# Feature state kept per head group on column and row tiles, with a third PSUM bank for the scores

## The chip, the cores and the metric

The kernel runs on one core of a Trainium2 chip. The metric is the device time of one execution in microseconds, as the median of several runs. TensorE (PE in the profile, PEld for its weight loads) multiplies; VectorE is DVE, ScalarE is ACT, GpSimd is POOL, SyncE is SP.

## What is computed

The input `x` is 16 x 512 tokens of 128 features. It is normalized, and two blocks are added to it: a causal attention whose weights are squared scores, and a second block of softmax attention followed by a layer of eight experts. The change touches the first block alone:

```python
q = rope(rmsnorm(split(x @ Wq.T + bq)))       # 16 heads of 8
k = rope(rmsnorm(split(x @ Wk.T + bk)))
v = split(x @ Wv.T + bv)
scores = einsum('bqhd,bkhd->bhqk', q, k)
pattern = square(scores / 8) * causal
z = einsum('bhqk,bkhd->bqhd', pattern, v)
return x + z @ Wo.T
```

Everything is fp32.

## The kernel before

The kernel has two stages. The first (to about 200 us) does the normalization and the softmax attention and stores its results to memory. The second takes one sequence of 512 tokens as a batch, 16 of them, in four tiles (c = 0 to 3) of 128 tokens, and does the squared attention and the experts. Each engine has a fixed order of work, written out in `pe_body`, `act_body`, `pool_body` and `dve_body`. A prime in a name (`qkv'0`) or the batch `n` marks work for the batch after the current one: while a batch's attention and experts run, the next one's inputs, `qkv`, root mean squares (`sq`, `ms`, `rr`), rope (`t1`, `t2`, `qr`) and gates are made. Semaphores carry all dependences, one for each kind of result.

The squared attention of a tile has two halves. Within the tile, `pe_scores` multiplies keys and queries for a group of four heads (block n = 4c + g) into a bank of `S_BANKS`, in 32x32 pieces of the TensorE array; ScalarE squares the bank into `pat` (`act_square`), GpSimd masks it (`pool_mask`), and `pe_values` multiplies it with the values into `B_Z`, in pieces of 128x32, one for each group of four heads. From all earlier tiles comes a state: the square of an 8-long dot product is a dot product of features, of which five offsets times eight are kept per head, 40 for a head, 640 in all. VectorE makes the features of keys (`fk`) and queries (`fq`), `pe_fq` transposes `fq` in five blocks of 128, ScalarE copies them out (`act_fqT`), `pe_state` accumulates features times values in five blocks of 128x128 (640 features by the 128 columns of all 16 heads), VectorE multiplies the sum with `featw`, which is zero where feature and column belong to different heads (`dve_state`), and `pe_values` adds state times features for tiles 1 to 3. The state's sums lie in two PSUM banks, `ST_A` (four blocks) and `ST_B` (the fifth).

PSUM has eight banks: two for the scores, three (`G_BANKS`) that all other products take in turn by the list `TURNS`, two for the state and `B_Z`. A product waits until what lay in its bank three turns before has been moved. Of the turns, `y0a` to `y3b` are the expert products (`pe_expert`, two halves for each tile), `q'` and `k'` turn the next batch's `qr`, `y1T'` turns the next batch's input of the experts. A block of scores n waits for the square of block n-2 (the semaphore `pat` at n-1), which used the same bank.

At the start, `dve_tables` fills `b1pad` and `rope`, and `dve_experts` copies the products of `pe_experts` to `mexp`. Between the stages VectorE clears the score banks, since the pieces above the diagonal are never written.

Of the kernel before, what the change touches and what calls it, by code (L numbers as in the profile page):

```python
# [13 lines left out]
P = 128  # L14
D = 128
# [8 lines left out]
FB = HA * OFF * DA // P  # L24
E, FF = 8, 512
# [82 lines left out]
def build(nc, t):  # L108
# [4 lines left out]
    with ctx:  # L113
# [25 lines left out]
        featw = loaded["featw"]  # L139
        jmask = loaded["jmask"]  # L140
# [23 lines left out]
def program(nc, block, prep, soft, squared):  # L164
# [185 lines left out]
    def _(dve):  # L350
# [57 lines left out]
def preparation(nc, t, bank, m):  # L408
# [99 lines left out]
    def tables_in(eng):  # L508

        eng.wait_ge(rope_ready, 3 * TT)  # L510
        eng.wait_ge(m_read, E)
        eng.wait_ge(cpad_ready, TT)
# [434 lines left out]
def squared_attention_and_experts(nc, t, bank, m):  # L947
# [7 lines left out]
    ident, wqkvT, woT, mexp, cpad, wg, bqkv, ln, rope, featw, jmask = (  # L955
        m[k] for k in ("ident", "wqkvT", "woT", "mexp", "cpad", "wg", "bqkv", "ln", "rope", "featw", "jmask"))
# [12 lines left out]
    state = [sb(f"state{i}", [P, FB, D]) for i in two]  # L969
# [7 lines left out]

    sq = sb("sq", [P, TT, H2, DA])
# [6 lines left out]
    qd = [sb(f"qd{i}", [P, TT, H2, DA + OFF - 1]) for i in two]  # L985
# [26 lines left out]
    S_BANKS, G_BANKS, ST_A, ST_B, B_Z = bank[0:2], bank[2:5], bank[5], bank[6], bank[7]  # L1012
# [12 lines left out]
        fk=TT - 1, fq=TT - 1, fqT=2 * (TT - 1), st_full=TT - 1, state=2 * (TT - 1),  # L1025
# [98 lines left out]
    def pe_scores(b, c, half):  # L1124

        pe.wait_ge(s["qm"].sem, s["qm"].by(b))
        pe.wait_ge(s["kT"].sem, s["kT"].by(b))
        for k in two:
            g = 2 * half + k
            n = c * GA + g  # L1130
            if n >= 2:
                pe.wait_ge(s["pat"].sem, s["pat"].by(b, n - 1))
            else:
                pe.wait_ge(s["pat"].sem, s["pat"].by(b.prev()))
            rows = slice(32 * g, 32 * g + 32)
            to = S_BANKS[k][:].rearrange("p (j q) -> p j q", j=GA)
            for r in range(P // ST):
                a = ST * r
                last = nc.tensor.matmul(to[a:a + ST, :, a:P], kT[b.parity][rows, c * P + a:c * P + a + ST],  # L1139
                                        qm[b.parity][rows, :, c * P + a:(c + 1) * P], start=True, stop=True, skip_group_check=True)  # L1140
            last.then_inc(s["s_full"].sem, 1)

    def pe_fq(b, c, turns):

        pe.wait_ge(s["fq"].sem, s["fq"].by(b, c))
        for k in range(FB):
            turn = turns[k // 4]
            if k % 4 == 0:
                pe.wait_ge(turn.prior.sem, turn.moved)
                to = turn.to  # L1150
            last = nc.tensor.transpose(to[:, k % 4 * P:(k % 4 + 1) * P], fq[(c + 1) % 2][:].rearrange("p h o i -> p (h o i)")[:, k * P:(k + 1) * P], ident[:])  # L1151
            if k in (3, FB - 1):
                last.then_inc(passed, 1)

    def pe_state(b, c):

        pe.wait_ge(s["fk"].sem, s["fk"].by(b, c + 1))
        if c == 0:
            pe.wait_ge(s["state"].sem, s["state"].by(b.prev()))
        else:  # L1160
            pe.wait_ge(s["state"].sem, s["state"].by(b, 2 * c))
# [7 lines left out]
    def pe_values(b, c):  # L1169
# [3 lines left out]
        else:  # L1173
            pe.wait_ge(s["z"].sem, s["z"].by(b, c))
            pe.wait_ge(s["fqT"].sem, s["fqT"].by(b, 2 * c))
            pe.wait_ge(s["state"].sem, s["state"].by(b, 2 * c))
# [172 lines left out]
    def act_square(b, c, half):  # L1349
        for k in two:  # L1350
# [7 lines left out]
            nc.scalar.activation(pat[c % 2][:, g * GA:(g + 1) * GA, :].rearrange("p j q -> p (j q)"), S_BANKS[k][:],  # L1358
# [168 lines left out]
    def dve_zero_scores():  # L1527

        for i in two:
            nc.vector.memset(S_BANKS[i][:], 0.0).then_inc(scores_zero, 1)  # L1530

    def scores_zeroed(eng):
        eng.wait_ge(scores_zero, 2)
# [66 lines left out]
    def dve_state(b, c):  # L1600
# [290 lines left out]
```

## Time and profile before

| | |
|---|---|
| median of 3 runs | 922.21 us (921.58 to 922.53) |
| the profiled execution | 919.14 us |
| its span, first to last instruction | 917.3 us |
| busy, TensorE matmul | 793.7 us (87%) |
| busy, VectorE | 707.5 us (77%) |
| busy, GpSimd | 502.2 us (55%) |
| busy, ScalarE | 433.9 us (47%) |
| mean granted TensorE clock | 0.931 |

Busy time is the union of an engine's instructions. The chain of waits is followed back from the last instruction: each step leads to what released it, or to the instruction before it on its engine.

### The profile page before, as it was taken

The numbers are of one execution on the slowest core, as the hardware profiler recorded it, in microseconds if no ns is written. First come the engines' busy times: TensorE is split into PE (matmuls) and PEld (weight loads), VectorE is DVE, ScalarE is ACT, GpSimd is POOL, SyncE is SP. The second block draws the span as 40 slices with busy tenths as digits, with TensorE's granted clock in tenths as the row PEclk, the third lists the DMA queues.
The fourth block names the chain that finished last, engine by engine and source line by source line (L and its number), as shares of the span: only waits on it lengthen the run. The fifth ranks groups of instructions, "written<-read, shape, count | busy, mean of one in ns | idle before, by whom it ended". The sixth has DMA issues, their size and how long they took to land.

```text
span 917.3 us, 22134 instructions
## 1 busy us (share of the span) xinstructions
PE 793.7 (87%) x8130; PEld 499.2 (54%) x8130; DVE 707.5 (77%) x1817; ACT 433.9 (47%) x929; POOL 502.2 (55%) x666
## 2 busy tenths in 40 slices
PE   3787888794989898989989998989898989889895
PEld 1655665572555565545555555555555545555553
DVE  1488888876597877788888888787877788888785
ACT  3388888833344343434443434444443444443441
POOL 4146667555356564647464655556564546473642
PEclk9799999995899997999999999999997999999998
DMA  9212223212001010101101010101010101000000
GB/s 271 70 50 80 70 74 93 75 51 69 1 14 36 13 37 13 36 13 36 28 21 48 9 40 13 35 13 36 13 37 12 36 13 36 22 26 25 2 14 12
DMA packets 42203, 36.49 MB, mean 40 GB/s; under 512 B 1744, under 2 KB 34544, under 8 KB 42096
## 3 DMA queue, kind: packets, MB, share of 16 engines
q1 hardware_dynamic: 40320, 29.37, 11.4%
q10 hardware_dynamic: 1776, 5.70, 2.0%
q8 instruction: 66, 1.08, 0.5%
q14 instruction: 41, 0.34, 0.1%
HBM read 22.48 MB, written 12.58 MB: 38 GB/s over the span
## 4 chain that ended last, share of the span: by engine, by line
PE 59%; POOL 13%; issue 9%; DVE 9%; ACT 8%; DMA 0%; POOLq 0%; DVEq 0%; ACTq 0%
PE bank L1236 11%; PE bank L1139 10%; POOL t L1468 6%; PE bank L1113 6%; PE bank L1184 5%; PE bank L1164 4%; PE bank L1178 4%; POOL pat L1444 3%; PE bank L1151 2%; DVE acc L1663 2%; DVE ms L1547 2%; PE bank L1194 2%; PE bank L1244 2%; ACT kTm L708 2%; DVE pT L869 2%
## 5 line engine op out<-in xcount | busy, mean ns | idle before, releaser
L1444 POOL TENSOR_SCALAR_AFFINE_SELECT pat<-pat 128x512 f32<-128x512 f32 x256 | 219.7, 884 | 233.6 <-ACT pat L1358 228.1
L1358 ACT ACTIVATE pat<-bank 128x512 f32<-128x512 f32 x256 | 138.9, 593 | 176.0 <-PE bank L1139 173.5
L1663 DVE SCALAR_TENSOR_TENSOR acc<-bank,w,acc 128x128 f32<-128x128 f32 x448 | 156.9, 350 | 27.8 <-PE bank L1236 14.1
L1236 PE MATMUL bank<-mexp,y1T 128*128 128x512 f32 x256 | 158.4, 704 | 8.3 <-DVE acc L1663 8.3
L1139 PE MATMUL bank<-qm,b_kT 32*32 32x512 f32 (+3 forms) x2048 | 145.4, 447 | 13.7 <-ACT pat L1358 12.0
L1236 PEld LDWEIGHTS bank<-mexp,y1T 128*128 128x128 f32 x256 | 43.3, 206 | 73.9 <-issue 42.7
L1376 ACT ACTIVATE zT<-bank 128x128 f32<-128x128 f32 x64 | 17.8, 278 | 131.4 <-PE bank L1184 131.4
L1178 PEld LDWEIGHTS bank<-fqT,state 128*128 128x128 f32 x480 | 64.4, 199 | 28.0 <-issue 27.9
L1184 PE MATMUL bank<-pat,vm 128*32 128x128 f32 x2048 | 70.0, 278 | 0.0
L1164 PEld LDWEIGHTS bank<-qkv,fk 128*128 128x128 f32 x480 | 61.6, 200 | 7.7 <-issue 7.7
L1164 PE MATMUL bank<-qkv,fk 128*128 128x128 f32 x480 | 64.3, 283 | 0.0
L1178 PE MATMUL bank<-fqT,state 128*128 128x128 f32 x480 | 63.2, 280 | 0.0
L1184 PEld LDWEIGHTS bank<-pat,vm 128*32 128x32 f32 x2048 | 52.6, 110 | 18.8 <-issue 12.9
L1121 PE MATMUL bank<-pack_early,qr 128*128 128x128 f32 x128 | 28.6, 366 | 37.8 <-DVE qr L1567 37.8
L1139 PEld LDWEIGHTS bank<-qm,b_kT 32*32 32x32 f32 x2048 | 25.6, 103 | 61.1 <-issue 51.4
L1468 POOL TENSOR_TENSOR t<-qn,rope 128x256 f32<-128x256 f32 x64 | 58.3, 941 | 0.0
L1113 PE MATMUL bank<-pack_weights,b_xT 128*128 128x384 f32 x128 | 54.0, 524 | 0.0
L675 PE MATMUL bank<-pack_early,oT 128*128 128x128 f32 x128 | 30.6, 327 | 25.1 <-ACT oT L723 25.1
L1542 DVE TENSOR_TENSOR qkv<-bank,pack_wide 128x384 f32<-128x384 f32 x64 | 34.0, 550 | 22.0 <-PE bank L1113 22.0
L1121 PEld LDWEIGHTS bank<-pack_early,qr 128*128 128x128 f32 x128 | 20.4, 188 | 54.5 <-DVE qr L1567 27.6
L1582 DVE TENSOR_TENSOR fq<-qd 128x640 f32<-128x640 f32 x48 | 46.5, 969 | 0.0
L869 DVE STREAM_TRANSPOSE pT<-pr 32x512 f32<-32x512 f32 x64 | 44.8, 701 | 1.5
(147 smaller groups left out, 1513.5 us busy)
## 6 DMA issues: line engine op xcount, KB each, us to landing
xs<-x_dram SPq DMA_DIRECT2D x16, 256.0 KB
xn_scratch<-xn SPq DMA_DIRECT2D x16, 256.0 KB
y_scratch<-y SPq DMA_DIRECT2D x16, 256.0 KB
b_xs<-x_dram SPq DMA_DIRECT2D x16, 256.0 KB, 3.3
b_xn<-xn_scratch SPq DMA_DIRECT2D x16, 256.0 KB, 3.6
b_y<-y_scratch SPq DMA_DIRECT2D x16, 256.0 KB, 2.8
out_dram<-outs SPq DMA_DIRECT2D x16, 256.0 KB, 2.5
w1T<-w1T_dram ACTq DMA_DIRECT2D x4, 512.0 KB, 11.7
```

The costliest lines, as they stand in the source:

```text
L869: nc.vector.transpose(pT[r, :, r], pr[r, :, :]).then_inc(s["pT"].sem, 1)
L1113: nc.tensor.matmul(to[:, 0:3 * D], xT[:, c * P:(c + 1) * P], wqkvT[:], start=True, stop=True).then_inc(passed, 1)
L1121: last = nc.tensor.transpose(to[:, c * P:(c + 1) * P], qr[:, c, which * D:(which + 1) * D], ident[:])
L1139: last = nc.tensor.matmul(to[a:a + ST, :, a:P], kT[b.parity][rows, c * P + a:c * P + a + ST], qm[b.parity][rows, :, c * P + a:(c + 1) * P] ...
L1164: last = nc.tensor.matmul(to, fk[c % 2][:].rearrange("p h o i -> p (h o i)")[:, k * P:(k + 1) * P], qkv[b.parity][:, c, 2 * D:3 * D], star ...
L1178: nc.tensor.matmul(B_Z[:, 0:P], state[(c - 1) % 2][:, k, :], fqT[(c + 1) % 2][:, k, :], start=(k == 0), stop=False, skip_group_check=True)
L1184: last = nc.tensor.matmul(B_Z[32 * g:32 * g + 32, 0:P], vm[b.parity][:, c, g * GA + j, :], pat[c % 2][:, g * GA + j, :], start=(c == 0 and ...
L1236: nc.tensor.matmul(to[:], y1T[b.parity][:, c * P:(c + 1) * P], mexp[:, half * 512:(half + 1) * 512], start=True, stop=True)\
L1358: nc.scalar.activation(pat[c % 2][:, g * GA:(g + 1) * GA, :].rearrange("p j q -> p (j q)"), S_BANKS[k][:], ACT.Square, scale=1.0 / DA).the ...
L1444: nc.gpsimd.affine_select(out=heads, in_=heads, compare_op=ALU.is_ge, fill=zero, base=0, pattern=[[0, GA], [1, P]], channel_multiplier=-1) ...
L1468: nc.gpsimd.tensor_tensor(t1[:, c], qn[:, c], rope[:, 0, c, :].unsqueeze(1).broadcast_to([P, H2, DA]), ALU.mult).then_inc(s["t1"].sem, 1)
L1663: nc.vector.scalar_tensor_tensor(out=acc[e % 2][:, c, :], in0=src[:, k * D:(k + 1) * D], scalar=w[b.parity][:, c, e:e + 1], in1=prior, op0 ...
```

## The change

The state is kept for four groups of four heads, each with its own 32 columns. `pe_fq` transposes the first 128 of the 160 features of each group into a bank, and the last 32 of each by a matmul with the identity into the four quarters of the rows of another. `pe_state` makes four products of 128 features by the group's own 32 columns, and four of the last 32 features by 32 columns, all in one bank (`B_ST`, 160 columns). VectorE multiplies it with `headw`, made at the start by five copies, in one instruction. `pe_values` takes the state in four 128x32 products and four 32x32 ones. The bank that `ST_B` had becomes the third of `S_BANKS`; block n of the scores uses bank (16 x batch + n) mod 3 and waits for the square of block n-3. One of the three banks is cleared later than the others. A buffer (`qd1`) is placed earlier in SBUF.

```diff
+        headw = sb("headw", [P, OFF, 32])
...
-        squared.dve_zero_scores()
+        squared.dve_zero_scores((0, 1))
         prep.tables_in(dve)
         soft.norm_stats1(s15)
         soft.gain(s14, dve)
+        squared.dve_zero_scores((2,))
         squared.dve_qn(b0)
...
+        featw, headw = m["featw"], m["headw"]
+        nc.vector.tensor_copy(headw[:, 0:GA, :], featw[:, 0, 0:32].unsqueeze(1).broadcast_to([P, GA, 32])).then_inc(rope_ready, 1)
+        for g in range(GA):
+            r = slice(32 * g, 32 * g + 32)
+            nc.vector.tensor_copy(headw[r, GA, :], featw[r, g + 1, r]).then_inc(rope_ready, 1)
...
-    state = [sb(f"state{i}", [P, FB, D]) for i in two]
+    state = [sb(f"state{i}", [P, OFF, 32]) for i in two]
...
-    S_BANKS, G_BANKS, ST_A, ST_B, B_Z = bank[0:2], bank[2:5], bank[5], bank[6], bank[7]
+    S_BANKS, G_BANKS, B_ST, B_Z = (bank[0], bank[1], bank[6]), bank[2:5], bank[5], bank[7]
...
-            if n >= 2:
-                pe.wait_ge(s["pat"].sem, s["pat"].by(b, n - 1))
+            if n >= 3:
+                pe.wait_ge(s["pat"].sem, s["pat"].by(b, n - 2))
             else:
-                pe.wait_ge(s["pat"].sem, s["pat"].by(b.prev()))
+                pe.wait_ge(s["pat"].sem, s["pat"].by(b.prev(), HA - 2 + n))
             rows = slice(32 * g, 32 * g + 32)
-            to = S_BANKS[k][:].rearrange("p (j q) -> p j q", j=GA)
+            to = S_BANKS[(HA * b.number + n) % 3][:].rearrange("p (j q) -> p j q", j=GA)
...
-            last = nc.tensor.transpose(to[:, k % 4 * P:(k % 4 + 1) * P], fq[(c + 1) % 2][:].rearrange("p h o i -> p (h o i)")[:, k * P:(k + 1) * P], ident[:])
+            if k < GA:
+                last = nc.tensor.transpose(to[:, k * P:(k + 1) * P], src[:, k, 0:P], ident[:])
+            else:
+                for g in range(GA):
+                    last = nc.tensor.matmul(to[32 * g:32 * g + 32, 0:P], src[:, g, P:FG], ident[:], start=True, stop=True)
...
-        for k in range(FB):
-            to = ST_A[:, k * P:(k + 1) * P] if k < 4 else ST_B[:, 0:P]
-            last = nc.tensor.matmul(to, fk[c % 2][:].rearrange("p h o i -> p (h o i)")[:, k * P:(k + 1) * P],
-                                    qkv[b.parity][:, c, 2 * D:3 * D], start=(c == 0 and k in (0, 4)), stop=(c == TT - 2),
+        src = fk[c % 2][:].rearrange("p h o i -> p (h o i)")
+        for g in range(GA):
+            nc.tensor.matmul(B_ST[:, 32 * g:32 * g + 32], src[:, FG * g:FG * g + P], qkv[b.parity][:, c, 2 * D + 32 * g:2 * D + 32 * g + 32],
+                             start=(c == 0 and g == 0), stop=(c == TT - 2), skip_group_check=True)
+        for g in range(GA):
+            last = nc.tensor.matmul(B_ST[32 * g:32 * g + 32, P:FG], src[:, FG * g + P:FG * (g + 1)],
+                                    qkv[b.parity][:, c, 2 * D + 32 * g:2 * D + 32 * g + 32], start=False, stop=(c == TT - 2),
                                     skip_group_check=True)
...
-            for k in range(FB):
-                nc.tensor.matmul(B_Z[:, 0:P], state[(c - 1) % 2][:, k, :], fqT[(c + 1) % 2][:, k, :], start=(k == 0), stop=False,
+            by_head, turned = state[(c - 1) % 2], fqT[(c + 1) % 2]
+            for g in range(GA):
+                nc.tensor.matmul(B_Z[32 * g:32 * g + 32, 0:P], by_head[:, g, :], turned[:, g, :], start=True, stop=False,
                                  skip_group_check=True)
+            for g in range(GA):
+                r = slice(32 * g, 32 * g + 32)
+                nc.tensor.matmul(B_Z[r, 0:P], by_head[r, GA, :], turned[r, GA, :], start=False, stop=False, skip_group_check=True)
...
-        nc.vector.tensor_tensor(state[c % 2][:, 0:4, :], ST_A[:].rearrange("p (k d) -> p k d", k=4), featw[:, 0:4, :], ALU.mult)\
+        nc.vector.tensor_tensor(state[c % 2][:], B_ST[:, 0:FG].rearrange("p (k d) -> p k d", k=OFF), headw[:], ALU.mult)\
             .then_inc(s["state"].sem, 1)
-        nc.vector.tensor_tensor(state[c % 2][:, 4, :], ST_B[:, 0:P], featw[:, 4, :], ALU.mult).then_inc(s["state"].sem, 1)
```

## Rows read from the trace of the kernel before

**Rows 1.** Waits over the whole span: us in total, times, longest us.

```profile
PE bank L1121 <- DVE qr L1567: 37.8, 16, 11.5
...
PE bank L1139 <- ACT pat L1358: 12.0, 15, 0.8
```

**Rows 2.** Chain of waits from 580 to 680 us: start, length, what.

```profile
608.42 2.08 PE bank L1236 x2
...
636.60 1.06 ACT sq L1321
...
643.92 3.68 POOL t L1468 x4
...
650.73 1.49 PE bank L1236 x2
```

**Rows 3.** TensorE's timeline, scores 00 to `xT`: start, us, instruction, count, [idle before].

```profile
616.03 1.07 PE L1139 MATMUL bank<-qm,b_kT 32*32 32x512 f32 x16
617.90 1.44 PE L1139 MATMUL bank<-qm,b_kT 32*32 32x512 f32 x16 [0.80 <-ACT pat L1358]
619.27 0.77 PE L1151 MATMUL bank<-pack_early,fq 128*128 128x128 f32 x5
619.87 1.28 PE L1164 MATMUL bank<-qkv,fk 128*128 128x128 f32 x10
620.99 0.60 PE L1106 MATMUL bank<-pack_early,b_xn 128*128 128x128 f32 x4
```

**Rows 4.** The same timeline later in that batch.

```profile
628.14 0.71 PE L1151 MATMUL bank<-pack_early,fq 128*128 128x128 f32 x5
628.68 1.28 PE L1164 MATMUL bank<-qkv,fk 128*128 128x128 f32 x10
...
631.64 1.02 PE L1236 MATMUL bank<-mexp,y1T 128*128 128x512 f32 x2
632.50 1.28 PE L1178 MATMUL bank<-fqT,state 128*128 128x128 f32 x10
633.71 1.08 PE L1184 MATMUL bank<-pat,vm 128*32 128x128 f32 x32
634.72 0.91 PE L1113 MATMUL bank<-pack_weights,b_xT 128*128 128x384 f32 x2
...
636.84 1.03 PE L1210 MATMUL bank<-pack_weights,y1T 128*128 128x8 f32 x8 [0.23 <-ACT y1T L1382]
637.80 1.07 PE L1139 MATMUL bank<-qm,b_kT 32*32 32x512 f32 x16
638.80 1.12 PE L1236 MATMUL bank<-mexp,y1T 128*128 128x512 f32 x2
639.76 1.28 PE L1164 MATMUL bank<-qkv,fk 128*128 128x128 f32 x10
```

**Rows 5.** The same timeline, bias product (32x128) and the one behind it.

```profile
613.86 1.15 PE L1244 MATMUL bank<-cpad,wT 32*128 32x128 f32 x8
614.94 1.16 PE L1194 MATMUL bank<-pack_weights,zT 128*128 128x128 f32 x8
```

**Rows 6.** Groups by line, state on VectorE: count, busy us, mean ns, idle before.

```profile
L1607 DVE TENSOR_TENSOR state<-bank,pack_weights 128x512 f32<-128x512 f32 x48 | 32.8, 684 | 4.9 <-PE bank L1164 4.4
```

**Rows 7.** Timeline of all engines from 24 to 52 us.

```profile
32.72 1.51 DVE L489 COPY b1pad<-pack_weights 128x16 f32<-128x16 f32 x8
34.13 0.15 DVE L492 TENSOR_TENSOR rope<-pack_weights,pack_wide 128x8 f32<-128x8 f32 x1
...
35.45 7.94 PE L467 MATMUL bank<-w,w1T 128*128 128x128 f32 x48 [4.46 <-DVE mexp L499]
```

**Rows 8.** Timeline of all engines from 198 to 236 us.

```profile
204.27 1.02 DVE L1530 MEMSET bank<- 128x512 f32 x2
...
207.52 1.21 DVE L1552 TENSOR_TENSOR qn<-qkv,rr 128x1024 f32<-128x1024 f32 x1
...
210.55 3.21 POOL L1468 TENSOR_TENSOR t<-qn,rope 128x256 f32<-128x256 f32 x4
```

**Rows 9.** Stretch 208 to 238 us: busy by engine (instructions), granted clock, DMA.

```profile
208.00:238.00 30.00, 18.95 (x130) 11.14 (x130) 16.25 (x34) 10.47 (x24) 13.66 (x15) 0.50 0.20 53
```

More of the change, by code:

```diff
@@ L24 @@
 FB = HA * OFF * DA // P
+FG = GA * OFF * DA
 E, FF = 8, 512
@@ L508, in tables_in @@
     def tables_in(eng):
-        eng.wait_ge(rope_ready, 3 * TT)
+        eng.wait_ge(rope_ready, 3 * TT + 1 + GA)
         eng.wait_ge(m_read, E)
@@ L947, in squared_attention_and_experts @@
 def squared_attention_and_experts(nc, t, bank, m):
-    ident, wqkvT, woT, mexp, cpad, wg, bqkv, ln, rope, featw, jmask = (
-        m[k] for k in ("ident", "wqkvT", "woT", "mexp", "cpad", "wg", "bqkv", "ln", "rope", "featw", "jmask"))
+    ident, wqkvT, woT, mexp, cpad, wg, bqkv, ln, rope, headw, jmask = (
+        m[k] for k in ("ident", "wqkvT", "woT", "mexp", "cpad", "wg", "bqkv", "ln", "rope", "headw", "jmask"))
     upper, ones, first, mhalf, lneps, eps, carry = (m[k] for k in ("upper", "ones", "first", "mhalf", "lneps", "eps", "carry"))
@@ L976, in squared_attention_and_experts @@
     outs = [sb(f"outs{i}", [P, TT, D]) for i in two]
+    second_qd = sb("qd1", [P, TT, H2, DA + OFF - 1])
     sq = sb("sq", [P, TT, H2, DA])
@@ L984, in squared_attention_and_experts @@
     qm = [sb(f"qm{i}", [P, GA, TT * P]) for i in two]
-    qd = [sb(f"qd{i}", [P, TT, H2, DA + OFF - 1]) for i in two]
+    qd = [sb("qd0", [P, TT, H2, DA + OFF - 1]), second_qd]
     vm = [sb(f"vm{i}", [P, TT, HA, 32]) for i in two]
@@ L1024, in squared_attention_and_experts @@
         va=1, ra=1, rb=1, rc=1, rr=1, qn=1, t1=TT, t2=2, qr=1, qd=2, qT=1, qm=GA, kT=1,
-        fk=TT - 1, fq=TT - 1, fqT=2 * (TT - 1), st_full=TT - 1, state=2 * (TT - 1),
+        fk=TT - 1, fq=TT - 1, fqT=2 * (TT - 1), st_full=TT - 1, state=TT - 1,
         s_full=HA, pat=HA, masked=HA, z_full=TT, z=TT, y1T=1, lg=1, top=1, sh=1, ge=1, gs=1, gr=1,
@@ L1145, in pe_fq @@
         pe.wait_ge(s["fq"].sem, s["fq"].by(b, c))
+        src = fq[(c + 1) % 2][:].rearrange("p h o i -> p (h o i)").rearrange("p (g f) -> p g f", g=GA)
         for k in range(FB):
@@ L1160, in pe_state @@
         else:
-            pe.wait_ge(s["state"].sem, s["state"].by(b, 2 * c))
-        for k in range(FB):
-            to = ST_A[:, k * P:(k + 1) * P] if k < 4 else ST_B[:, 0:P]
-            last = nc.tensor.matmul(to, fk[c % 2][:].rearrange("p h o i -> p (h o i)")[:, k * P:(k + 1) * P],
-                                    qkv[b.parity][:, c, 2 * D:3 * D], start=(c == 0 and k in (0, 4)), stop=(c == TT - 2),
+            pe.wait_ge(s["state"].sem, s["state"].by(b, c))
+        src = fk[c % 2][:].rearrange("p h o i -> p (h o i)")
[5 more added lines that the diff above has]
+                                    qkv[b.parity][:, c, 2 * D + 32 * g:2 * D + 32 * g + 32], start=False, stop=(c == TT - 2),
                                     skip_group_check=True)
@@ L1175, in pe_values @@
             pe.wait_ge(s["fqT"].sem, s["fqT"].by(b, 2 * c))
-            pe.wait_ge(s["state"].sem, s["state"].by(b, 2 * c))
-            for k in range(FB):
-                nc.tensor.matmul(B_Z[:, 0:P], state[(c - 1) % 2][:, k, :], fqT[(c + 1) % 2][:, k, :], start=(k == 0), stop=False,
+            pe.wait_ge(s["state"].sem, s["state"].by(b, c))
+            by_head, turned = state[(c - 1) % 2], fqT[(c + 1) % 2]
+            for g in range(GA):
+                nc.tensor.matmul(B_Z[32 * g:32 * g + 32, 0:P], by_head[:, g, :], turned[:, g, :], start=True, stop=False,
                                  skip_group_check=True)
+            for g in range(GA):
+                r = slice(32 * g, 32 * g + 32)
+                nc.tensor.matmul(B_Z[r, 0:P], by_head[r, GA, :], turned[r, GA, :], start=False, stop=False, skip_group_check=True)
         pe.wait_ge(s["vm"].sem, s["vm"].by(b))
@@ L1357, in act_square @@
                 act.wait_ge(s["z_full"].sem, s["z_full"].by(b.prev(), TT - 1 + c))
-            nc.scalar.activation(pat[c % 2][:, g * GA:(g + 1) * GA, :].rearrange("p j q -> p (j q)"), S_BANKS[k][:],
+            nc.scalar.activation(pat[c % 2][:, g * GA:(g + 1) * GA, :].rearrange("p j q -> p (j q)"), S_BANKS[(HA * b.number + n) % 3][:],
                                  ACT.Square, scale=1.0 / DA).then_inc(s["pat"].sem, 1)
@@ L1524, in zeros_in, with dve_zero_scores @@
         eng.wait_ge(zeroed.sem, zeroed.by(Batch(0, 0)))
-    def dve_zero_scores():
-        for i in two:
+    def dve_zero_scores(banks):
+        for i in banks:
             nc.vector.memset(S_BANKS[i][:], 0.0).then_inc(scores_zero, 1)
     def scores_zeroed(eng):
-        eng.wait_ge(scores_zero, 2)
+        eng.wait_ge(scores_zero, 3)
     def dve_qkv(b, c, turn):
```

## Prediction

> **What bounds the kernel now.** I read the list of waits first, then the chain of waits over two batches in the middle of the second stage, then TensorE's own timeline over the same stretch. In the list the reader is to see how little TensorE waits there: for the turned queries and keys (`qr`) once per batch, and for ScalarE's square of the scores 15 times, 0.80 us each [rows 1]. The first wait is 1.75 us in a usual batch: 37.8 us over 16, less the 11.5 of the first one, over 15. The chain then shows why TensorE's 1.75 us are no reserve. One batch lasts 42.3 us (from one `y3a`, the first expert product of the last tile, to the next, 608.42 to 650.73 us), and it is a loop of two parts [rows 2]. In part B (from `sq` at 636.60 to `y3a`, 14.1 us) the end is set off TensorE: square, sum, reciprocal root, Newton steps, two masks, the rope products `t` on GpSimd, `qr`, four expert sums. In part A (from `y3a` round to the next batch's `y1T` and `sq`, 28.2 us) the chain lies on TensorE, instruction behind instruction, in the order that `pe_body` writes. So what the change saves or costs on TensorE in part A shortens or lengthens each of 15 loops; what it does in part B goes into the 1.75 us.
>
> By `pe_body`, part A holds the third `pe_values`, then of the next batch `pe_scores` 00 and 01, `pe_fq` 1, `pe_state` 0, `pe_fq` 2, `pe_state` 1 and `pe_values` 1. Part B holds `pe_fq` 3, `pe_state` 2 and `pe_values` 2.
>
> **Prices, from starts of groups on TensorE's timeline.** An fp32 matmul is two instructions. Between wide (128x128) neighbours, ten of `pe_state` take 1.12 us (619.87 to 620.99) [rows 3], 0.112 each with 128 moving columns. Eight of the logits, with only 8 moving columns, take 0.96 with a change of form behind them (636.84 to 637.80) [rows 4]. So an instruction with 128 stationary columns takes about 0.11 us however few columns move: its weight load is what counts.
>
> Four narrow matmuls (128x32, one for each 32 columns of the array) run side by side: 32 instructions take 1.01 us (633.71 to 634.72) [rows 4], that is eight rounds of 0.11 and 0.12 left over. A change of form has a price. Ten wide instructions take 1.12 before a wide one but 1.21 before a narrow one (632.50 to 633.71) [rows 3, 4]: 0.10 to leave. A pair of expert matmuls takes 0.86 between wide neighbours, and 0.96 where scores lie before it (631.64 to 632.50 and 638.80 to 639.76) [rows 4]: 0.10 to come back. So a narrow block put between wide ones costs 0.10 + 0.12 + 0.10 beside its rounds. From one narrow form to another (128x32 to 32x32) nothing is shown. The bounds are 0, if the array takes it as one form, and 0.22, the price from narrow to wide (0.12 and 0.10). Near them is the bias product (32x128), which differs from its neighbour L1194 in rows alone: its eight take 1.08 against 0.90 for eight rounds [rows 5]. So rows alone change the form. I take 0.12, since what is loaded behind it is narrow.
>
> **The change part by part** (us for one call; plus is slower).
>
> `pe_fq`. Before, five transposes, 0.54 (628.14 to 628.68) [rows 4]. After, four transposes (0.44), 0.10 to leave, four narrow fp32 matmuls (8 instructions, two rounds, 0.22), 0.12, and 0.10 to come back: 0.98. **+0.43.**
>
> `pe_state`. Before 1.12. After, four matmuls with 128 stationary and 32 moving columns: 8 x 0.112 = 0.90, although a quarter of the columns moves. Then 0.10 to leave and two narrow rounds of 32 columns. These are not shown: from 0.05 (a quarter of a round each) to 0.22; I take 0.10. Then 0.12. Ahead of scores that makes 1.22 against 1.21 before: **0** (`pe_state` 1 and 2). Ahead of the wide `xT` (`pe_state` 0) another 0.10: **+0.20**.
>
> `pe_values` 1 to 3. Before, the state's ten wide instructions and the change to narrow, 1.21. After, 0.10 to leave the expert product, two narrow rounds 0.22, 0.12 to the 32x32 form, two rounds 0.22, 0.12 to the 128x32 form of the values: 0.78. **-0.43.** The two 32x32 rounds are bounded from 0.22 (four tiles at once) to 0.88 (eight in turn); the scores' four tiles of one row group and one bank run at once, so I take the low end. The Trainium skill's page TensorEngine Tiling (Restrictions and Gotchas, PSUM pressure) has it that different row tiles cannot access one PSUM bank at the same time, and these four have four row groups and all write `B_Z`; by it the eight would go in turn. No row of this trace has two row groups in one bank.
>
> `pe_scores`. Block n now waits for the square of n-3, not of n-2. Before, blocks 0 and 1 run together, block 2 waits 0.80 for the first square (617.90), and block 3 waits for the second, so that this pair takes 1.37, to 619.27 [rows 3], where an unhindered pair takes 1.00 (637.80 to 638.80) [rows 4]. After, block 2 goes beside 0 and 1 into the third bank, but block 3 waits for the very square that block 2 waited for. The stall stays; only the stagger goes. **-0.37**, at least 0 (if block 2 slows the first two as much) and at most -0.37, as the first square is no earlier. The other calls have no such wait (15 waits, 15 batches).
>
> VectorE's `state`. L1607 takes 0.68 for 512 columns [rows 6] and L1609 goes; the one new product of 160 columns costs between 0.21 (in proportion) and 0.68. That is a good part of a microsecond 48 times over, and I count it at nothing: none of the three lies on the chain, where VectorE's pieces are `ms`, `qr` and the expert sums ahead of `y3a`, and `dve_state` 2 comes after those. If that cover were not there, up to 0.5 a batch would be won.
>
> Once only. Five copies into `headw` come ahead of VectorE's copies of `mexp`, for which TensorE's 48 matmuls of the expert tables wait 4.46 us [rows 7]. Eight copies of 16 columns take 1.41, 0.18 each, from 32.72 to 34.13; the large one I put at 0.24, four small at 0.07 to 0.18: 0.5 to 1.0, I take **+0.7**. The third memset, 0.51 by L1530, comes ahead of `qn`; GpSimd begins `t` at 210.55, 1.82 after `qn` ends at 208.73 [rows 8], so it is hidden there. Without that cover it costs 0.5.
>
> **The sum.** One loop: two `pe_values` -0.86, two `pe_fq` +0.86, `pe_state` +0.20 and 0, scores -0.37: -0.17. Fifteen loops: -2.6. The first batch's part A lies largely where the clock is granted at 0.50, the lower level of 1.2 GHz [rows 9], so its `pe_fq` 1 counts double; with `pe_fq` 2, `pe_values` 1 and, as the two pairs of scores don't follow each other there, half of the scores' gain: +0.86 + 0.43 - 0.43 - 0.2 = +0.66. Behind the last batch nothing waits for `qr`, so its part B counts: +0.43 - 0.86 = -0.43. With the +0.7 at the start, -1.6 us. The profiled execution took 919.14 us (span 917.3 and 1.8 around it), so 917.5, or 0.998 of before. Its median of three runs is 922.21, and there the same step makes **920.6 us**.
>
> **Rivals.**
>
> *The two narrow forms count as one.* Then five changes a loop (two in each `pe_values`, one behind `pe_state` 1) are free: 5 x 0.12 x 15 = 9 more, about 911.5. For it: no row shows such a change. Against: rows 5. Chance 0.15.
>
> *The four 32x32 products of `pe_values` run in turn*, since they write one bank: 0.66 more a call, 1.32 a loop, 20 us in all, 940. It decides from 0.12 a call on (a loop is then 0.07 longer, and with the ends slower than before). For it: row groups that run at once in this kernel, as the scores' pairs, have a bank each. Against: the four write different partitions. By the page named above this is the case. Chance 0.07.
>
> *A change between narrow forms costs the full 0.22.* Five a loop add 0.50, +7.5: 928. Chance 0.08.
>
> *The third bank does nothing*: block 2 slows 0 and 1. Then 0.37 x 15 = 5.6 come back, 926. Against: blocks of different row groups already run two together in the time of one, and even a block 2 behind them is done before the square that block 3 waits for. Chance 0.05.
>
> My own case holds the other 0.65, from 916 to 925. Its width comes from the clock. After the wait for `qr` TensorE runs a stretch at half speed (`y3a` takes 1.49 there against 0.86, and 2.08 in the batch before [rows 2, 4]); a second such stretch in a few batches, or one fewer, is about 1 us each.
>
> **Numbers.** About 0.2%, 1.8 us, is what a measurement of this kernel can tell from no change. My case straddles that edge: of its 0.65, 0.28 is faster, 0.32 same, 0.05 slower. With the rivals: faster 0.43, same 0.32, slower 0.25. The range leaves out the far rivals and is 911 to 926.
>
> **What would show it.** After: ten starts of `pe_state` become 16 in about 1.2 us; `pe_fq` lasts near 1.0 up to the next group; from the state's first product to the values' end 1.8 instead of 2.2; the stall of 0.8 for ScalarE stays but stands before one block, not two; the wait for `qr` is still near 1.75; VectorE's busy time falls by 20 us or more without the span. Wrong would be: a chain in which VectorE or GpSimd takes part A, 32x32 products one behind another, or no loss between the narrow forms.

## The result, and the profile after

The changed kernel takes 917.84 us as the median against 922.21 us before, a ratio of 0.9944 [0.9922, 0.9966]: faster by 0.6%. One of its five executions, at 934.79 us, ran at a lower granted clock than the others (0.901) and is left out of the ratio. The forecast was 920.6. The profiled executions show nothing of this: 919.36 us after, 919.14 before. The reason for that, TensorE's granted clock, is half of the story.

TensorE's waits over the span (total us, times, longest):

```profile
PE bank L1131 <- DVE qr L1589: 38.9, 16, 12.0
...
PE bank L1149 <- ACT pat L1380: 9.5, 15, 0.6
...
PE bank L1206 <- POOL pat L1466: 6.1, 15, 0.4
```

Against [rows 1] the wait for `qr` stays (1.79 us a batch), that for ScalarE's square falls from 0.80 to 0.64, and a new one of 0.41 stands before the values of `pe_values` 2. It lies in part B, which stays 14.15 us (14.13 before), so it costs nothing.

TensorE's timeline of one batch, to be set beside [rows 3] and [rows 4]:

```profile
609.11 1.11 PE L1131 MATMUL bank<-pack_early,qr 128*128 128x128 f32 x4 [1.79 <-DVE qr L1589]
610.53 2.08 PE L1258 MATMUL bank<-mexp,y1T 128*128 128x512 f32 x2 [0.31 <-DVE acc L1684]
...
619.22 1.14 PE L1149 MATMUL bank<-qm,b_kT 32*32 32x512 f32 x24
621.00 1.04 PE L1149 MATMUL bank<-qm,b_kT 32*32 32x512 f32 x8 [0.64 <-ACT pat L1380]
621.97 0.66 PE L1163 MATMUL bank<-pack_early,fq 128*128 128x128 f32 x4
622.55 0.43 PE L1166 MATMUL bank<-pack_early,fq 128*32 128x128 f32 x8
622.91 1.08 PE L1179 MATMUL bank<-qkv,fk 128*128 128x32 f32 x8
623.92 0.27 PE L1182 MATMUL bank<-qkv,fk 128*32 128x32 f32 x8
624.12 0.66 PE L1116 MATMUL bank<-pack_early,b_xn 128*128 128x128 f32 x4
...
624.81 1.07 PE L1149 MATMUL bank<-qm,b_kT 32*32 32x512 f32 x16
...
631.32 0.60 PE L1163 MATMUL bank<-pack_early,fq 128*128 128x128 f32 x4
631.85 0.43 PE L1166 MATMUL bank<-pack_early,fq 128*32 128x128 f32 x8
632.21 1.08 PE L1179 MATMUL bank<-qkv,fk 128*128 128x32 f32 x8
633.22 0.27 PE L1182 MATMUL bank<-qkv,fk 128*32 128x32 f32 x8
633.42 1.07 PE L1149 MATMUL bank<-qm,b_kT 32*32 32x512 f32 x16
...
635.16 1.02 PE L1258 MATMUL bank<-mexp,y1T 128*128 128x512 f32 x2
636.12 0.43 PE L1197 MATMUL bank<-fqT,state 128*32 128x128 f32 x8
636.47 0.42 PE L1201 MATMUL bank<-fqT,state 32*32 32x128 f32 x8
636.82 1.08 PE L1206 MATMUL bank<-pat,vm 128*32 128x128 f32 x32
```

The two pairs of scores that lie together last 2.75 us up to the transposes (619.22 to 621.97) instead of 3.24. Eight 128x32 instructions and eight 32x32 ones of `pe_values` take 0.35 each, start to start: the four 32x32 tiles run side by side.

What the change does to a loop must be read where the clock is at its upper level throughout, since a lowered clock hides it. One such loop in each trace, from one `sq` to the next by the chain of waits, lasts 41.60 us before (250.24 to 291.84) and 40.89 after (426.10 to 466.99). So the work of a loop is shorter by 0.7 us, not by the 0.17 forecast. Yet the stretch from the second `sq` to the last, 14 loops, got longer. Before (window, its length, busy time and instructions of each engine, granted clock, DMA):

```profile
core 0: us, PE busy (x) PEld busy (x) DVE busy (x) ACT busy (x) POOL busy (x), PEclk, DMA share, GB/s
250.24:853.67 603.43, 556.37 (x5657) 332.17 (x5656) 489.04 (x1190) 257.08 (x576) 340.71 (x420) 0.95 0.09 25
```

After:

```profile
246.81:854.76 607.95, 560.19 (x6462) 293.41 (x6454) 469.48 (x1148) 257.28 (x575) 342.55 (x421) 0.93 0.09 25
```

Fourteen loops of 40.9 would be 572 us; 608 passed, at a mean granted clock of 0.93. The batch of the timeline above shows how it is lost:

```profile
595.60:607.60 12.00, 11.32 (x149) 5.64 (x147) 9.74 (x23) 6.66 (x18) 8.75 (x13) 1.00 0.01 3
607.60:611.00 3.40, 1.58 (x5) 1.18 (x6) 3.26 (x9) 2.49 (x5) 3.13 (x4) 0.69 0.02 5
611.00:614.40 3.40, 3.40 (x8) 1.46 (x7) 1.95 (x8) 0.75 (x2) 0.00 (x0) 0.50 0.04 12
614.40:617.80 3.40, 3.40 (x55) 1.92 (x55) 2.65 (x8) 0.28 (x1) 0.00 (x0) 0.80 0.22 66
```

Behind the 1.79 us without work the clock goes to 0.50 (1.2 of 2.4 GHz), in which `y3a` and `y3b` (L1258) take 2.08 and 1.92 instead of about 1.1. In two of the 14 loops of either trace it falls a second time, behind the stall in the scores. In the 14 loops of the profiled executions half speed adds up to 58 us before and 89 after. Of these 31 us, 20 come from longer stretches behind the wait for `qr` (6.8 instead of 3.4 us in eight loops after, in two before), 10 from the two second stretches (3.4 us each before, 6.8 and 10.2 after). This pair of executions overstates the difference behind the two medians: their mean granted clocks are 0.931 and 0.917, where in the later runs the kernel before had mostly 0.928 to 0.930 in executions of about 922 us, and the other three counted executions of the changed kernel had 0.919 to 0.921.

One more reading: where in the loop the 0.7 comes from. `y3a`, the second turn (`k'`) and VectorE's work beside them, before (timeline of all engines):

```profile
264.24 0.68 DVE L1607 TENSOR_TENSOR state<-bank,pack_weights 128x512 f32<-128x512 f32 x1
...
264.37 1.12 PE L1236 MATMUL bank<-mexp,y1T 128*128 128x512 f32 x2 [0.76 <-DVE acc L1663]
...
265.25 0.17 DVE L1644 TENSOR_TENSOR carry<-bank,carry 128x8 f32<-128x8 f32 x1
...
265.56 0.63 PE L1121 MATMUL bank<-pack_early,qr 128*128 128x128 f32 x4
```

After:

```profile
440.11 0.31 DVE L1629 TENSOR_TENSOR state<-bank,headw 128x160 f32<-128x160 f32 x1
...
440.25 1.12 PE L1258 MATMUL bank<-mexp,y1T 128*128 128x512 f32 x2 [0.76 <-DVE acc L1684]
...
440.56 0.17 DVE L1665 TENSOR_TENSOR carry<-bank,carry 128x8 f32<-128x8 f32 x1
...
441.21 0.60 PE L1131 MATMUL bank<-pack_early,qr 128*128 128x128 f32 x4
```

`k'` uses the bank of the ranks, and that is free when `dve_rank` has written `carry` (`turn.prior` in the code). VectorE runs `dve_rank` behind `dve_state` 2. Before, `carry` ends at 265.42 and `k'` starts at 265.56, 1.19 behind `y3a`; after, `carry` ends at 440.73 and `k'` starts 0.96 behind `y3a`, as soon as `y3a` is through. From `y3a` to `y3b` it is 1.82 before (chain, 264.37 to 266.19) and 1.56 after: 0.26 us that the prediction had put at nothing. It shows only where the clock is up: in a batch where `y3a` itself runs at half speed, `k'` waits for `y3a` before the change too (608.42 to 610.28, with `carry` done at 609.46). The loop is then

| part of a loop at full clock | forecast | measured |
|---|---|---|
| two pairs of scores | -0.37 | -0.49 |
| two `pe_values` | -0.86 | -0.82 |
| `pe_fq` and `pe_state` (1.75 to 2.10, 2.36 to 2.84) | +1.06 | +0.83 |
| `y3a` to `y3b`, by VectorE's state | 0 | -0.26 |
| sum | -0.17 | -0.74 |

### The profile page after: what moved, and what is told of

It reads as the page before. It is cut to its first block, busy times and chain, and to the rows that moved or that the text cites. A ratio compares the mean times of both kernels' runs of the same rounds, so it can differ in the third digit from the quotient of the medians.

```text
span 917.6 us, 23916 instructions
## 1 busy us (share of the span) xinstructions
PE 792.5 (86%) x9042; PEld 451.7 (49%) x9042; DVE 685.7 (75%) x1775; ACT 434.2 (47%) x929; POOL 504.1 (55%) x666
## 4 chain that ended last, share of the span: by engine, by line
PE 59%; POOL 13%; issue 9%; DVE 9%; ACT 9%; DMA 0%; POOLq 0%; ACTq 0%; DVEq 0%
PE bank L1258 11%; PE bank L1149 10%; POOL t L1490 6%; PE bank L1206 6%; PE bank L1123 6%; PE bank L1179 4%; POOL pat L1466 3%; DVE acc L1684 2%; DVE ms L1569 2%; ACT kTm L717 2%; PE bank L1163 2%; PE bank L1216 2%; PE bank L1266 2%; PE bank L684 2%; ACT sq L1343 2%
## 5 line engine op out<-in xcount | busy, mean ns | idle before, releaser
L1466 POOL TENSOR_SCALAR_AFFINE_SELECT pat<-pat 128x512 f32<-128x512 f32 x256 | 212.7, 860 | 242.0 <-ACT pat L1380 236.4
L1258 PE MATMUL bank<-mexp,y1T 128*128 128x512 f32 x256 | 164.3, 728 | 8.8 <-DVE acc L1684 8.8
L1149 PE MATMUL bank<-qm,b_kT 32*32 32x128 f32 (+3 forms) x2048 | 141.7, 451 | 11.3 <-ACT pat L1380 9.5
L1258 PEld LDWEIGHTS bank<-mexp,y1T 128*128 128x128 f32 x256 | 46.0, 219 | 75.9 <-issue 45.2
L1179 PEld LDWEIGHTS bank<-qkv,fk 128*128 128x128 f32 x384 | 49.3, 196 | 13.8 <-issue 13.8
L1179 PE MATMUL bank<-qkv,fk 128*128 128x32 f32 x384 | 51.6, 279 | 0.0
L1131 PEld LDWEIGHTS bank<-pack_early,qr 128*128 128x128 f32 x128 | 22.3, 197 | 56.9 <-issue 28.6
L717 ACT ACTIVATE kTm<-bank,pack_early 32x512 f32<-32x512 f32 x64 | 43.5, 680 | 4.8 <-PE bank L645 3.6
L1684 DVE SCALAR_TENSOR_TENSOR acc<-bank,w,b_y 128x128 f32<-128x128 f32 x64 | 22.2, 347 | 29.9 <-PE bank L1258 28.2
```

The costliest lines, as they stand in the source:

```text
L717: nc.scalar.activation(kTm[r, h, :], B_K[r, :], ACT.Identity, bias=bcol[r, 1:2]).then_inc(s["k"].sem, 1)
L1131: last = nc.tensor.transpose(to[:, c * P:(c + 1) * P], qr[:, c, which * D:(which + 1) * D], ident[:])
L1179: nc.tensor.matmul(B_ST[:, 32 * g:32 * g + 32], src[:, FG * g:FG * g + P], qkv[b.parity][:, c, 2 * D + 32 * g:2 * D + 32 * g + 32], start= ...
L1258: nc.tensor.matmul(to[:], y1T[b.parity][:, c * P:(c + 1) * P], mexp[:, half * 512:(half + 1) * 512], start=True, stop=True)\
L1466: nc.gpsimd.affine_select(out=heads, in_=heads, compare_op=ALU.is_ge, fill=zero, base=0, pattern=[[0, GA], [1, P]], channel_multiplier=-1) ...
L1684: nc.vector.scalar_tensor_tensor(out=acc[e % 2][:, c, :], in0=src[:, k * D:(k + 1) * D], scalar=w[b.parity][:, c, e:e + 1], in1=prior, op0 ...
```

## Experiments

My theory after this reading: TensorE's terms hold, the state's two forms cancel, the third bank and VectorE's shorter state win 0.75 us a loop, and the lowered clock behind TensorE's pauses takes over half of it back. Rivals: the third bank is worth nothing and the gain is VectorE's alone; the clock has nothing to do with the pauses; the narrow products themselves bring the clock down. Times stand beside runs of the kernel before on the same chip, and the ratios are to these. They took 922.4 to 923.1 us as the median, but 918.4 on the chip of e11 and e12; a direct comparison of times from two chips is rough by that much. Loops are from `sq` to `sq`, the 14 from the second on; times in them are counted from `sq`.

**e1_two_banks: the change without its third bank.**

```diff
-            if n >= 3:
-                pe.wait_ge(s["pat"].sem, s["pat"].by(b, n - 2))
+            if n >= 2:
+                pe.wait_ge(s["pat"].sem, s["pat"].by(b, n - 1))
...
-            to = S_BANKS[(HA * b.number + n) % 3][:].rearrange("p (j q) -> p j q", j=GA)
+            to = S_BANKS[k][:].rearrange("p (j q) -> p j q", j=GA)
```

> The changed kernel, but with the two score banks of before and their waits; the bank of the fifth state block lies idle. If the third bank saves what the changed trace shows, 3.23 us to 2.75 us from the first block of scores to the transposes, 0.48 us come back in each of 15 loops: 7 us over the changed kernel's 917.8, so 923 to 926 us, no faster than before. Rival: the stall for ScalarE only moved from block 2 to block 3 and the third bank is worth nothing: 917 to 919.

951.36 us, 1.0304 [1.0271, 1.0336], far above both expectations. The four loops at full clock last 41.37, so the bank is worth 0.49 us a loop, as the timeline said. But nine of 14 loops last 47.6: half speed for 3.4 us behind the wait for `qr`, and for 10.2 us from 25 us on, behind the stall in the scores. Without the bank the kernel is 3% slower than before, though its loop at full clock is shorter (41.37 against 41.61). The clock, not the work, decides here.

**e2_before_fill and e3_after_fill: TensorE's wait for `qr` filled.** Two products of no use go into the bank of the turned queries ahead of the wait, in the kernel before (e2) and after (e3).

```diff
-        pe.wait_ge(s["qr"].sem, s["qr"].by(b))
         pe.wait_ge(turn.prior.sem, turn.moved)
         to = turn.to
+        for _ in range(fill):
+            nc.tensor.matmul(to[:], ident[:], mexp[:, 0:512], start=True, stop=True)
+        pe.wait_ge(s["qr"].sem, s["qr"].by(b))
...
-            pe_turn_qk(n, 0, T("q'"))
+            pe_turn_qk(n, 0, T("q'"), fill=2)
```

> The kernel before, with two added 512-column products ahead of the wait for qr (their result is overwritten by the transposes), so that TensorE works where it stood still for 1.75 us. If the half-speed stretch of each batch comes from this stall, the loops run as the one at full clock in the trace of before, 41.6 us instead of 43.1 on average: 20 us less, 898 to 904 us, and the granted clock near 1 in the second stage. Rival: the stall is not what lowers the clock, or the added products delay the turn of the queries: 920 to 930.

> The changed kernel with the same two added products. At full clock its loop took 40.88 us against 41.61 before: 0.73 x 15 = 11 us under the kernel before with the added products, 888 to 893 us. So the change would be worth 1.2% where the clock stays up, against 0.6% where it falls. Rival: the change is worth 4 to 5 us whatever the clock: then 894 to 899, or half a per cent under the other kernel.

e2: 905.58 us, 0.9814 [0.9799, 0.9828]. e3: 889.07 us, 0.9635 [0.962, 0.965]. TensorE's timeline in e2:

```profile
260.91 1.96 PE L1120 MATMUL bank<-mexp,pack_early 128*128 128x512 f32 x4
262.82 0.66 PE L1123 MATMUL bank<-pack_early,qr 128*128 128x128 f32 x4
```

The wait is gone from the timeline, the turn comes no earlier, and 17 us (e2 against before) and 29 us (e3 against the change as made) are won by products that nobody reads: this is the clock, not the work. No loop falls behind `qr` any more. In e2 five of 14 still fall once (43.14 instead of 41.55), for 3.4 us from 24.9 us on, behind the scores' stall of 0.80; in e3 one (44.04 instead of 40.88). The five falls leave e2 a little above its range.

**e5_rank_first: VectorE's state off the path, in the kernel before.**

```diff
-        dve_state(b, 2)
         dve_rank(n, T("rank'"))
+        dve_state(b, 2)
```

> The kernel before with one edit: VectorE makes the ranks ahead of the third state product, not behind it. In a loop at full clock the turn of the keys waits for the ranks, and this saves what the shorter state product saved there, 0.26 us. If that matters only at full clock (1 loop of 14 in the trace of before), nothing measurable: 921 to 923. Rival: the state product on VectorE lies on the path of every loop: 15 x 0.26 = 4 us less, 918.

917.8 us, 0.9951 [0.9938, 0.9964]. The loop at full clock is 41.36 instead of 41.61, the 0.25 of the table. By the medians, two lines in another order win as much time as the whole change. That is the rival's number, but the trace does not show the rival's mechanism: the other loops last 42.3, 43.05 and 45.6 as before, since `y3a` is slowed there, and the 14 loops of the profiled execution are only 0.4 us shorter (603.06 against 603.43). The 0.25 is shown for a loop at full clock; where the rest of the 4.6 us between the medians comes from is not. The executions of e5 had a granted clock of 0.931 to 0.934, most of those of the kernel before on that chip 0.928 to 0.930.

**e4_fq_wide: the change without its narrow transposes.** Four offsets of a group's heads form a block of 128 features, and the fifth offset of all heads a block of its own, so that `pe_fq` is five wide transposes again.

```diff
-                for g in range(GA):
-                    last = nc.tensor.matmul(to[32 * g:32 * g + 32, 0:P], src[:, g, P:FG], ident[:], start=True, stop=True)
+            last = nc.tensor.transpose(to[:, k % GA * P:(k % GA + 1) * P], src[:, k * P:(k + 1) * P], ident[:])
```

> The changed kernel with the features laid out so that the first four offsets of a group of heads make one block of 128 and the fifth offset of all heads makes the fifth; VectorE needs two products for it where one did. The fifth block is then turned by one wide transpose, not by four narrow products; state and values keep their narrow parts. By the changed trace the narrow part of each pe_fq and the way back from it cost 0.36 + 0.10 us, two of them on the path: 0.9 us a loop at full clock, 13 us in all; at the changed kernel's clock some 900 to 908 us. Rival: VectorE's six extra products a batch are on the path, then no gain: 917 or more. The clock can add or take 10 us, so the loop at full clock is to be read from the trace: 40.0 us against 40.88.

899.94 us, 0.9728 [0.9696, 0.9759]; full clock 39.98, 0.9 less than the change's 40.88, for two calls of `pe_fq`. Most loops of the profiled execution (891.51 us, the fastest of six) run at 40.96, with 3.4 us at half speed from 12.7 on; 6.8 us behind `qr` stand in one loop, where the changed kernel has them in eight.

**e6_fifth_wide: that, and the fifth block wide in state and values too.** State and `headw` then have 256 columns.

```diff
-        for g in range(GA):
-            last = nc.tensor.matmul(B_ST[32 * g:32 * g + 32, P:FG], src[:, GA * P + 32 * g:GA * P + 32 * g + 32],
-                                    qkv[b.parity][:, c, 2 * D + 32 * g:2 * D + 32 * g + 32], start=False, stop=(c == TT - 2),
-                                    skip_group_check=True)
+        last = nc.tensor.matmul(B_ST[:, P:2 * P], src[:, GA * P:FB * P], qkv[b.parity][:, c, 2 * D:3 * D], start=False, stop=(c == TT - 2),
+                                skip_group_check=True)
...
+            nc.tensor.matmul(B_Z[:, 0:P], by_head[:, P:2 * P], turned[:, GA, :], start=True, stop=False, skip_group_check=True)
...
-            for g in range(GA):
-                r = slice(32 * g, 32 * g + 32)
-                nc.tensor.matmul(B_Z[r, 0:P], by_head[r, GA, :], turned[r, GA, :], start=False, stop=False, skip_group_check=True)
```

> As the one before, and the fifth block is wide in the state and the values too: one 128x128 product each (the state's mask makes the other groups' columns zero), with the only change of form in pe_values just ahead of the narrow products that share it with the values. At full clock the values' state part falls from 0.80 to 0.54 us, fq with state from 2.10 to 1.76; 1.2 us a loop, 39.7 us against 40.88, 18 us in all: 898 to 905 us at the changed kernel's clock. Rival: VectorE, with wider state products and twice as many feature products, becomes the bound: the loop stays above 40.5.

889.61 us, 0.9653 [0.962, 0.9687], below the expected range; full clock 39.50. TensorE's timeline in it:

```profile
621.15 0.71 PE L1160 MATMUL bank<-pack_early,fq 128*128 128x128 f32 x5
621.69 0.98 PE L1173 MATMUL bank<-qkv,fk 128*128 128x32 f32 x8
622.51 0.47 PE L1175 MATMUL bank<-qkv,fk 128*128 128x128 f32 x2
622.90 1.07 PE L1147 MATMUL bank<-qm,b_kT 32*32 32x512 f32 x16
...
625.51 0.38 PE L1188 MATMUL bank<-fqT,state 128*128 128x128 f32 x2
625.82 0.43 PE L1190 MATMUL bank<-fqT,state 128*32 128x128 f32 x8
626.07 1.06 PE L1196 MATMUL bank<-pat,vm 128*32 128x128 f32 x32
```

Transposes and state products are 1.75 us up to the scores, as in the kernel before; the state's part of `pe_values` is 0.56. The changes of form inside the three functions are gone, but for the one into the narrow products of `pe_values`, and 1.4 us of a loop with them (40.88 to 39.50): that is what the narrow fifth block had cost.

**e7_fifth_wide_fill: e6 with the wait for `qr` filled as in e2.**

> The same with the two added products ahead of the wait for qr. At full clock 15 loops of 39.7 us instead of 40.88: 889.1 - 18 = 871 us, 868 to 875. Rival: the added products now delay the turn of the queries, or another pause lowers the clock: 880 to 890.

876.3 us, 0.9487 [0.9458, 0.9515], between the two expectations. Eleven of 14 loops at 39.53; three at 42.7, with 6.8 us at half speed from 24 us on, behind the scores' stall.

**e8_two_banks_fill: e1 with the wait for `qr` filled.** It has the wait for ScalarE's square of e2, 0.80 us, and differs from it in the forms of the state's products and what follows from them: VectorE's state is shorter, and of TensorE's small waits 0.41 us ahead of the values replaces 0.23 ahead of the logits (both in part B).

> The changed kernel with two score banks and the added products. Its pauses are then those of the kernel before with the added products, and only the form of fq, state and values differs. If the pauses alone set the clock, it has that kernel's one half-speed stretch of 3.4 us in three loops and its loop at full clock is 41.37 - 0.06: 902 to 905 us. Rival: the narrow products keep the clock down once it has fallen, as in the run with two banks (stretches of 10.2 us): 910 to 925.

950.77 us, 1.0271 [1.0224, 1.0317], above both expectations. The falls behind `qr` are gone, and yet every loop falls for 6.8 or 10.2 us from 23 to 25 us on. TensorE's timeline there:

```profile
635.12 1.44 PE L1151 MATMUL bank<-qm,b_kT 32*32 32x512 f32 x16 [0.80 <-ACT pat L1382]
...
637.43 1.49 PE L1181 MATMUL bank<-qkv,fk 128*128 128x32 f32 x8
...
640.38 1.94 PE L1151 MATMUL bank<-qm,b_kT 32*32 32x512 f32 x16
642.24 2.08 PE L1260 MATMUL bank<-mexp,y1T 128*128 128x512 f32 x2
```

So that stall alone doesn't set the clock: the same 0.80 us are followed by 3.4 us at half speed in five of the 14 loops of e2, where the wide products come behind it, and by two to three times as much in every loop of e8, where the narrow ones do.

**e9_fill_both and e10_two_banks_fill_both: the scores' stall filled as well,** in e7 and in e8, with one product in the bank of the next transposes.

```diff
-    def pe_scores(b, c, half):
+    def pe_scores(b, c, half, spare=None):
...
+            if spare is not None and k == 1:
+                pe.wait_ge(spare.prior.sem, spare.moved)
+                nc.tensor.matmul(spare.to[:, 0:256], ident[:], mexp[:, 0:256], start=True, stop=True)
...
-            pe_scores(b, 0, 1)
+            pe_scores(b, 0, 1, spare=T("fq1a"))
```

(In e10, and in e11 below, it is `k == 0`, as the wait is a block earlier there.)

> The kernel of e7_fifth_wide_fill with one product of 256 columns (identity times a weight, never read) put into the bank of the next transposes ahead of the fourth block of scores of a batch, where TensorE stands 0.64 us for ScalarE's square. In e7 every fall of the clock that is left (3 of 14 loops, 42.7 against 39.5 us, half speed from 24 us after sq) begins 2 to 3 us behind that stall. If stalls are what the clock falls behind, those 3 x 3.2 = 10 us go: about 867, at most 3 more if the product and its two changes of form outlast the stall by 0.2 in each loop. Rival: the narrow products that follow bring it down by themselves; then the falls stay and the time is 876 to 880.

> The kernel of e8_two_banks_fill (narrow state products, two score banks, the wait for qr filled; 950.8 us, half speed for 6.8 or 10.2 us in every loop from 23 to 25 us after sq) with one product of 256 columns ahead of the third block of scores, where TensorE stands 0.80 us for ScalarE's square. If the fall needs that stall as well as the narrow products, it goes: loops of 41.4 to 41.6 instead of 44.5 to 46.1, 15 x 4 = 60 us less, about 890. Rival: the narrow products behind the scores are enough by themselves; then every loop still falls and the time stays at 940 to 955.

e9: 864.86 us, 0.9365 [0.9341, 0.9389]. All 14 loops last 39.53, at a granted clock of 1.00:

```profile
248.80:802.24 553.44, 533.35 (x5741) 300.45 (x5740) 483.35 (x1232) 257.29 (x576) 343.27 (x421) 1.00 0.10 27
```

It is the fastest kernel of the study, 53 us below the change as made. e10: 898.76 us, 0.9734 [0.9698, 0.977], above the 890 expected, though 13 of 14 loops last 41.37 and one falls; 52 us less than e8 by one product a batch:

```profile
644.57 0.70 PE L1145 MATMUL bank<-mexp,pack_early 128*128 128x256 f32 x2
645.35 1.53 PE L1154 MATMUL bank<-qm,b_kT 32*32 32x512 f32 x16
```

With two banks, the narrow products without the stall leave the clock up in 13 of 14 loops, and with the stall ahead of them it falls in every loop (e8). The rival that the narrow form is enough by itself falls. That it is the narrow form, and not something else that came with it, that makes e8 worse than e2 is argued, not shown.

**e11_before_fill_both and e12_after_fill_both: the change with the clock held.** e2 and e3 with the scores' stall filled by the edit of e10 and e9.

> The kernel of e2_before_fill (before, with the wait for qr filled) with one product of 256 columns also ahead of the third block of scores of a batch, where TensorE stands 0.80 us. The five falls of 1.6 us that e2 had left begin 2 to 3 us behind that stall; they go: 14 loops of 41.55, 905.6 - 8 = 897.6 us. Rival: something else than the stall brings them; then 905.

> The kernel of e3_after_fill (after, with the wait for qr filled) with one product of 256 columns also ahead of the fourth block of scores, where TensorE stands 0.64 us. e3 had one fall of 3.2 us behind that stall; it goes: 14 loops of 40.88, 889.1 - 3 = 886 us. Against e11 this is the change with the clock held: 15 loops of 0.67 less are 10 us, and the once-only terms within 1 us, so 10 to 12 us between the two. Rival: with both stalls filled the change is worth the 4 to 5 us of the plain kernels, because something other than the clock takes the rest; then 892 to 893.

e11: 894.87 us, 0.9746 [0.9729, 0.9762], all loops 41.54. e12: 887.33 us, 0.9663 [0.9645, 0.9682], all loops 40.87. No loop of either falls. The 14 loops of e11, then of e12:

```profile
248.36:829.92 581.56, 566.48 (x5741) 329.15 (x5740) 487.50 (x1190) 257.12 (x575) 342.49 (x420) 1.00 0.09 26
252.74:824.86 572.12, 555.78 (x6546) 289.56 (x6538) 467.72 (x1148) 257.12 (x575) 343.03 (x421) 1.00 0.09 27
```

The loop differs by 0.67, 9.4 us over the 14 loops of the profiled executions, and the medians by 7.5, less than the 10 to 12 expected. The rest is taken back outside the loops, some two us by the medians and three in the profiled executions: that of e12 reaches its second `sq` 4.4 us later (252.74 against 248.36, with 61 us at half speed until then against 55), and behind the last `sq` it is 1.4 us shorter. How much of that is the clock of the first stage and how much the change is open; with equal time at half speed there (e2 and e3, 58 us each) the second `sq` is only 0.4 later (250.50 against 250.09). The rival (4 to 5 us, as for the plain kernels) does not fit a loop that is shorter by 0.67 fourteen times, though the medians lie between it and the expectation.

## Why the prediction came out near, and where it was wrong

The time lies 2.8 us below the forecast and inside the range, but partly by luck, because two misses offset each other: a loop's work was shortened four times as much as forecast, about 11 us over 15 loops at full clock instead of 2.6, and the lowered clock, which the sum held constant, took part of it back. Some 6 to 7 us are missing from the result. By the medians about 3 of them are the clock's: the change is worth 7.5 us with the clock held in the loops (e11, e12) and 4.4 without. The other 3 or so are the work done only once and time outside the loops, and stay in part unexplained.

- *What bounds the kernel.* Right as to the loop: part B is unchanged (14.13 and 14.15), and all that was won lies between `y3a` and the next `sq`. Wrong in one place: between `y3a` and `k'` part A waited for VectorE (below).
- *`pe_fq`, `pe_state`.* Forecast +0.43 and +0.63 for the two pairs, measured +0.35 and +0.48. Leaving the wide form costs 0.10 (four transposes 0.53, eight state products 1.01), the narrow blocks 0.36 and 0.20, as worked out. The 0.10 to come back was charged in full, and eight state products behind narrow transposes still took 1.01: nearly nothing of it is paid there. That eight instructions with 128 stationary and 32 moving columns take eight tenths of the ten with 128 moving ones was right.
- *`pe_values`.* Forecast -0.43, measured -0.41. The change between narrow forms costs 0.35 less two rounds of 0.11, that is 0.13 (taken: 0.12), so the rivals of a free change and of one at 0.22 both fall.
- *32x32 products in turn.* Fell: eight took 0.35 with the change of form, where in turn they would take 0.88. By the Trainium skill's page TensorEngine Tiling (Restrictions and Gotchas, PSUM pressure) different row tiles cannot access one bank at the same time; the trace does not agree for four tiles with different rows and different output partitions, and the measurement decides.
- *Scores.* Mis-sized: -0.37 forecast as the most that could be won, -0.49 measured, by the timeline and by e1. The first square is indeed no earlier: in both traces it begins 1.12 to 1.13 behind the start of the first block (272.40 for 271.28, and 447.62 for 446.49) and takes 0.60. But the stall ends 1.78 behind that start instead of 1.87 (448.27 and 273.15). This 0.09 is what the bound left out; why TensorE goes on sooner behind the square no run shows. The last block alone then takes 0.97 where the pair took 1.37, 0.40 instead of 0.37. The rival of a third bank that does nothing falls with e1.
- *VectorE's state counted at nothing.* This step failed: in a loop at full clock it was on the path. The list of what lies on the chain had `y3a`'s sums but not `k'`, whose bank waits for the ranks, behind `dve_state` 2. It named the price if the cover were not there, "up to 0.5 a batch"; it was 0.26, and e5 has 0.25 by the order on VectorE alone.
- *Start.* The five copies into `headw`, forecast 0.7 (0.5 to 1.0):

```profile
32.81 0.21 DVE L495 COPY headw<-pack_weights 128x128 f32<-128x128 f32 x1
32.94 0.78 DVE L498 COPY headw<-pack_weights 32x32 f32<-32x32 f32 x4
...
35.08 7.41 PE L470 MATMUL bank<-w,w1T 128*128 128x128 f32 x48 [5.42 <-DVE mexp L508]
```

They take 0.94 up to the first `rope`, and TensorE waits 5.42 for `mexp` instead of 4.46 [rows 7], the high end of the bound.
- *The clock.* The sum held it constant, with "a second such stretch in a few batches, or one fewer" as its width; this step failed. Second stretches stand in two loops of 14 in either trace. What grew is the length of the stretches, behind `qr` above all, and in 14 loops the profiled execution had 31 us more at half speed. In the changed kernel a loop with 3.4 us of it is 1.4 to 1.6 longer (42.26 to 42.52 against 40.88), not 1. That the clock was a missing term, and that its falls in these loops hang on TensorE's two pauses, e2, e3 and e9 to e12 show by filling them. The Trainium skill's page TensorE: Matmul & The Clock Gate (section HAM oscillation) describes a loop that loses the clock in every round by a wait for a DMA of some 3 to 5 us. A loss in every round is what e8 shows too, but with a stall of 0.80 us; with the same stall e2 has it in five rounds of 14.
- *Open.* Why the changed kernel's stretches behind `qr` are longer, and why the clock stays up behind the scores' stall in most loops with wide products (e2) and in none with narrow ones and two banks (e8), while with narrow ones and three banks, where the stall is 0.64 us, it stays up in 13 of 14 (e3), no run here settles.

## What to carry to other kernels

Compare loops of equal granted clock before judging an edit: here the same work took 40.9 or 48.5 us, and a term of 0.7 us was invisible in the profiled span. Where TensorE bounds the loop, look at its short pauses first, since filling one of them with a product that nobody reads won as much as 52 us (e8 to e10), more than ten times what the change won. And follow every reuse of a buffer or bank behind an engine's in-order queue before calling that engine's work hidden: the swap of e5 made the loop at full clock 0.25 us shorter, with two lines of code.

## What was not expected of the hardware

- A wait of 0.64 to 1.8 us in a loop where TensorE is otherwise busy is followed, from its last half microsecond to 3 us behind it, by 3.4 to 10.2 us at 1.2 GHz in many loops; filled, the clock stays at 1.00 over 553 us (e9).
- With the same stall of 0.80 us the fall is 3.4 us in five of 14 loops with wide state products (e2), 6.8 to 10.2 us in every loop with narrow ones (e8).
- Four 32x32 tiles with four row groups write different partitions of one PSUM bank side by side, eight instructions in 0.35 us.
